# Top-two experts: outputs scaled and added into the residual rows by the scatter; feed-forward norms write each tile once

## The chip, the cores and the metric

The kernel runs on one core of one Trainium2 chip. The metric is the device time in microseconds. One execution was profiled; three more give the median that is shown.

## What is computed

A residual stream x of 4096 tokens by 256 columns goes through six sub-layers. Each feed-forward layer is added with weight one half to its input:

```python
x = x + 0.5 * _L0_ffn_ref(_layernorm(x), ...)   # switch: one expert of 8, capacity 256
x = x + _L0_attn_ref(_layernorm(x), ...)        # linear attention
x = x + 0.5 * _L0_ffn_ref(_layernorm(x), ...)
x = x + 0.5 * _L1_ffn_ref(_layernorm(x), ...)   # top two of 8 experts, capacity 640
x = x + _L1_attn_ref(_layernorm(x), ...)        # causal softmax attention
x = x + 0.5 * _L1_ffn_ref(_layernorm(x), ...)
```

The top-two layer sends each token to its two likeliest experts, scales what each returns by the token's normalised weight for it, and adds the two; a token that finds an expert full gets nothing from that one:

```python
disp = zeros((E, capacity + 1, D)).at[se, pos].set(xf[st])[:, :capacity]
eo = einsum('ecf,efd->ecd', silu(disp @ wg) * (disp @ wu), wd)
contrib = eo[se, min(pos, capacity - 1)] * (sw * keep)[:, None]
out = zeros_like(xf).at[st].add(contrib)
```

## The kernel before

x lies in SBUF (`m.x`) as 32 tiles of 128 tokens by 256 columns. The work is a sequence of stages. In each, every engine runs its own list of instructions with semaphores between them; at the end (lines 43 to 47) all engines meet, SP clears the stage's semaphores, and the next stage begins. A feed-forward layer (`ffn`) is three stages, run for `switch_a`, `switch_b`, `top2_a` and `top2_b` (`top_a`, `top_b` in the trace).

`route_stage`: DVE takes the statistics of the tiles (line 125), and `norm_loop_dve` then normalises each tile twice (line 184): once into a ring `tile` that PE transposes, once into `m.xn`. PE (`norm_loop_pe`, line 225) transposes tile t+2 in two halves into PSUM, and for tile t multiplies the transposed tile with the router's weights (line 408): 128 rows by 32 columns stationary, output in one of four groups of 32 partitions by the tile's number. ACT copies the transposed tile out of PSUM (line 203) and, once for four tiles, the router's products (line 389). DVE's first instruction of a tile waits for the transposes of the tile eight before. PE works tile by tile: two transposes, two matrix products, and so on; each of these f32 instructions is two in the trace. After eight turned-back transposes (line 415) DVE forms the logits (line 452 or 454), and a long chain on DVE (softmax, the choice of experts, for the top two a search of thresholds, places, and tables of one-hot rows) ends with `m.fetch` (which token each expert slot holds) and `m.place` (the row of `expert_outs` where its output goes; row T + token for a token's second expert). Meanwhile SP stores `m.xn` to DRAM as `tokens`, for the switch layers also to `expert_outs`; in `switch_a` it then stores four 1 MB pieces of zeros to the second half of `expert_outs` (line 364).

`experts_stage`: POOL gathers the rows of an expert by indirect DMA (line 926: two DMAs of 128 rows for a switch expert, five for a top-two expert) and scatters its outputs (line 943). PE transposes the rows and does the products, in f32 split in two parts; ACT and DVE evacuate and split. DVE copies each output tile from PSUM to `yo` (line 889, for top two a plain copy). POOL's list for expert e is: wait for the scatter of e-2, gather e+2, scatter e.

`combine_stage`: SP fetches `expert_outs` in pieces of 1 MB (line 966; four for a switch layer, eight for a top-two layer) and DVE multiplies each tile with its gate and adds it to `m.x` (line 984: 32 or 64 instructions). In `top2_b` SP also stores each finished quarter to `out` (line 972).

After `top2_a` comes `norm_and_values_stage` of the causal attention, which takes the statistics of `m.x` (line 125), normalises, transposes and projects with `wv`, loaded by SP at its start (line 1027).

Of the kernel before, what the change touches and what calls it, by code (L numbers as in the profile page):

```python
# [14 lines left out]
ALU = mybir.AluOpType  # L15
# [51 lines left out]
def make_constants(nc, ctx):  # L67
# [12 lines left out]
    m.pool_dma = [ctx.enter_context(nc.semaphore(f"pool_dma{n}")) for n in range(4)]  # L80
# [86 lines left out]
def norm_buffers(nc, ctx, name):  # L167
    def sb(n, shape, dt=F32):
        return ctx.enter_context(nc.sbuf_tensor(f"{name}_{n}", shape, dt))

    return NormBuffers(
        stats=sb("stats", [P, NT, 6]), mean=sb("mean", [P, NT]), var=sb("var", [P, NT]),
        rstd=sb("rstd", [P, NT]), t0=sb("t0", [P, NT]), t1=sb("t1", [P, NT]),
        tile=sb("tile", [P, RING, D]), xT=sb("xT", [P, XR, D]))


def norm_loop_dve(nc, dve, s, m, b):

    with dve.Fori(0, NT // RING) as g:
        for j in range(RING):  # L180
            t = g * RING + j
            dve.wait_ge(s.transposed, t + 1)
            for out, sem in ((b.tile[:, j, :], s.normed), (m.xn[:, t, :], s.kept)):
                nc.vector.tensor_scalar(out, m.x[:, t, :], b.mean[:, bass.ds(t, 1)], b.rstd[:, bass.ds(t, 1)],
                                        ALU.subtract, ALU.mult).then_inc(sem, 1)


def norm_loop_act(nc, act, s, b, psT, keeps_turned=False, extra=None):
# [7 lines left out]
    def tiles(g, first):  # L196
        for j in range(RING):
# [3 lines left out]
            if keeps_turned:  # L201
                act.wait_ge(s.kept, t + (RING + 1 - XR))
            nc.scalar.copy(b.xT[:, j % XR], psT[:, j % XR, 0:D]).then_inc(s.xT_ready, 1)
            if extra and j == RING // 2 - 1 and not first:
                extra(g - 1, 1)
            if extra and j == RING - 1:
                extra(g, 0)

    tiles(0, True)
    with act.Fori(1, NT // RING) as g:  # L210
        tiles(g, False)
    if extra:
        extra(NT // RING - 1, 1)
# [55 lines left out]
def route_stage(nc, m, w, top2, x_in):  # L269
# [10 lines left out]
    with ExitStack() as ctx:  # L280
# [3 lines left out]
        b = norm_buffers(nc, ctx, name)  # L284
# [20 lines left out]
        zeros = sb("zeros", [P, FETCH, D]) if first else None  # L305
# [14 lines left out]
        psP, psS = psC[:, 0], psC[:, 1]  # L320
        psB = psT[:, 1:4, 0:NT * E]
# [5 lines left out]
        with stage(nc, name, NORM_SEMS + " w_in made step to_exp exped asked counted asked_bit "  # L327
                                         "counted_bit bit_step hot table_made stored zeroed w_padded read turned_back x_in0 x_in1 x_in2 x_in3") as (block, s):
# [16 lines left out]
            def _(sp):  # L345
# [6 lines left out]
                copies = [m.tokens] if top2 else [m.tokens, m.outs[0:T, :]]  # L352
                for f in range(NT // FETCH):
                    tiles = slice(f * FETCH, (f + 1) * FETCH)
                    rows = slice(f * FETCH * P, (f + 1) * FETCH * P)
                    sp.wait_ge(s.kept, (f + 1) * FETCH)
# [3 lines left out]
                if first:  # L360
                    sp.wait_ge(s.zeroed, 1)
                    for f in range(NT // FETCH):
                        rows = slice(T + f * FETCH * P, T + (f + 1) * FETCH * P)
                        sp.dma_start(m.outs[rows, :].rearrange("(t p) d -> p t d", p=P), zeros[:])\
                            .then_inc(s.stored, 16)
                sp.wait_ge(s.stored, 16 * (NT // FETCH) * (len(copies) + (1 if first else 0)))

            @block.gpsimd
            def _(pool):
# [7 lines left out]
                if first:  # L377
                    pool.memset(zeros[:], 0.0).then_inc(s.zeroed, 1)
# [7 lines left out]
            def _(act):  # L386
                def logits_out(g, half):
                    act.wait_ge(s.projected, g * RING + (4 * half + 4 + XR))
                    nc.scalar.copy(turned[:, bass.ds(g * (RING // 4) + half, 1), :],
                                   psR[:, half:half + 1, 0:P]).then_inc(s.read, 1)  # L390

                norm_loop_act(nc, act, s, b, psT, extra=logits_out)
# [1941 lines left out]
```

## Time and profile before

| | |
|---|---|
| median of 3 runs | 3999.22 us (3997.93 to 4008.24) |
| the profiled execution | 3996.7 us, of which its span 3994.9 us |
| PE busy | 3254.8 us, 81% of the span |
| DVE busy | 2681.8 us, 67% |
| ACT busy | 2010.2 us, 50% |
| POOL busy | 427.1 us, 11% |
| mean TensorE clock that was granted | 0.882 of full |
| moved by DMA | 267.05 MB, 67 GB/s over the span |

The span runs from the first to the last instruction of the profiled execution. A stage begins where the one before it has ended on every engine, so a stage's length adds to the span, and an engine's share of busy time over the whole says little: what counts is the engine or transfer that each stage waits for last.

### The profile page before, as it was taken

What the parts mean: (1) busy time and instruction counts of PE and PEld (TensorE: products, weight loads), DVE (VectorE), ACT (ScalarE), POOL (GpSimd) and SP (SyncE); (2) the same over time, 40 slices, a digit from 0 to 9 for tenths busy, and PEclk for the clock granted to TensorE, in tenths of its full rate; (3) what the DMA queues carried; (4) which work ended last, traced back from release to release, by engine and by line L of the source; (5) the groups of instructions that cost most, each with busy time, mean ns of one, the idle gap of its engine ahead of it and who ended that gap; (6) DMA issues with size and microseconds to landing.
All of it is one profiled execution on the core that took longest, in us unless ns stands there. A gap on an engine that the chain in (4) does not pass through costs nothing. (4 is left out here: it accounts for less than half of the span.)

```text
span 3994.9 us, 80720 instructions
## 1 busy us (share of the span) xinstructions
PE 3254.8 (81%) x29466; PEld 2103.1 (53%) x29466; DVE 2681.8 (67%) x4349; ACT 2010.2 (50%) x4173; POOL 427.1 (11%) x508
## 2 busy tenths in 40 slices
PE   3958799639429995769999999999999999529994
PEld 2932588529219995423444444444444444319994
DVE  5656245667665555578878888888888772665554
ACT  2726244218104442206777777677777768204441
POOL 1310011303002210300000000000000000012210
PEclk7979799869759998868989999999999999759997
DMA  7414777234213222240001000100000000113223
GB/s 234 154 58 130 83 80 83 24 133 170 87 41 110 102 93 98 110 136 2 18 10 26 18 18 11 26 18 18 13 20 10 6 6 2 43 47 116 96 88 138
DMA packets 221704, 267.05 MB, mean 67 GB/s; under 512 B 19456, under 2 KB 181120, under 8 KB 221184
## 3 DMA queue, kind: packets, MB, share of 16 engines
q1 hardware_dynamic: 210688, 234.01, 22.2%
q0 software_dynamic: 10752, 29.37, 2.1%
q8 instruction: 183, 3.00, 0.3%
q14 instruction: 81, 0.66, 0.1%
HBM read 184.40 MB, written 78.91 MB: 66 GB/s over the span
## 5 line engine op out<-in xcount | busy, mean ns | idle before, releaser
L1791 DVE TENSOR_REDUCE attn_pmax<-attn_psS 128x2 f32<-128x1024 f32 (+3 forms) x1152 | 1289.0, 1135 | 223.1 <-PE attn_psS L1685 133.5
L1769 ACT ACTIVATE attn_prob<-attn_psS 128x512 f32<-128x512 f32 (+3 forms) x2304 | 1167.1, 562 | 497.4 <-PE attn_psS L1704 373.1
L1729 PE MATMUL attn_psO<-attn_prob,causal_values 128*17 128x256 f32 (+2 forms) x8464 | 684.1, 396 | 15.0 <-ACT attn_oT L1775 15.0
L1679 PE MATMUL attn_psS<-causal_K,causal_Q 50*128 50x512 f32 (+3 forms) x2304 | 587.0, 504 | 61.1 <-DVE attn_pmax L1791 47.0
L1704 PE MATMUL attn_psS<-causal_Q,causal_K 50*128 50x512 f32 (+3 forms) x2304 | 511.4, 435 | 19.5 <-ACT attn_prob L1769 17.4
L1679 PEld LDWEIGHTS attn_psS<-causal_K,causal_Q 50*128 50x128 f32 x2304 | 232.6, 194 | 521.9 <-issue 336.7
L1704 PEld LDWEIGHTS attn_psS<-causal_Q,causal_K 50*128 50x128 f32 x2304 | 244.9, 191 | 107.4 <-ACT attn_prob L1769 58.9
L1729 PEld LDWEIGHTS attn_psO<-attn_prob,causal_values 128*17 128x17 f32 x8464 | 142.1, 96 | 258.1 <-issue 128.3
L1645 POOL MEMSET causal_Q<- 2x1024 f32 x64 | 60.5, 945 | 1509.2 <-PE attn_psS L1710 1464.2
L2186 DVE TENSOR_TENSOR favor_a<-favor_psA,favor_mask 128x512 f32<-128x512 f32 x128 | 82.5, 686 | 140.7 <-PE favor_psA L2006 140.6
L637 PE MATMUL top_b_x_psG<-top_b_x_aTp,top_b_x_w1p 128*128 128x320 f32 x768 | 135.0, 312 | 3.0 <-DVE top_b_x_w1p L840 3.0
L637 PE MATMUL top_a_x_psG<-top_a_x_aTp,top_a_x_w1p 128*128 128x320 f32 x768 | 134.9, 311 | 3.0 <-DVE top_a_x_w1p L840 3.0
L637 PE MATMUL top_b_x_psU<-top_b_x_aTp,top_b_x_w1p 128*128 128x320 f32 x768 | 134.2, 310 | 0.0
L637 PE MATMUL top_a_x_psU<-top_a_x_aTp,top_a_x_w1p 128*128 128x320 f32 x768 | 134.2, 310 | 0.0
L874 DVE TENSOR_TENSOR last_x_normed<-top_b_x_sg,top_b_x_psU 128x320 f32<-128x320 f32 x128 | 62.4, 487 | 105.0 <-ACT top_b_x_sg L802 105.0
L874 DVE TENSOR_TENSOR x_normed<-top_a_x_sg,top_a_x_psU 128x320 f32<-128x320 f32 x128 | 62.3, 487 | 104.8 <-ACT top_a_x_sg L802 104.8
L802 ACT ACTIVATE top_b_x_sg<-top_b_x_psG 128x320 f32<-128x320 f32 x128 | 56.1, 438 | 146.2 <-PE top_b_x_psU L637 145.7
L802 ACT ACTIVATE top_a_x_sg<-top_a_x_psG 128x320 f32<-128x320 f32 x128 | 56.1, 438 | 146.0 <-PE top_a_x_psU L637 145.6
L637 PE MATMUL top_b_x_psY<-top_b_x_w2p,top_b_x_hidp 128*128 128x256 f32 x960 | 121.5, 285 | 0.0
L637 PE MATMUL top_a_x_psY<-top_a_x_w2p,top_a_x_hidp 128*128 128x256 f32 x960 | 121.5, 285 | 0.0
L637 PEld LDWEIGHTS top_b_x_psG<-top_b_x_aTp,top_b_x_w1p 128*128 128x128 f32 x768 | 119.1, 190 | 3.4 <-issue 3.4
L637 PEld LDWEIGHTS top_a_x_psG<-top_a_x_aTp,top_a_x_w1p 128*128 128x128 f32 x768 | 119.1, 190 | 3.4 <-issue 3.4
(624 smaller groups left out, 5063.1 us busy)
## 6 DMA issues: line engine op xcount, KB each, us to landing
x_normed<-in_L_ffn_w SPq DMA_DIRECT2D x32, 1024.0 KB, 6.4
qk_pairs<-causal_split_parts SPq DMA_DIRECT2D x32, 512.0 KB, 2.7
tokens<-x_normed SPq DMA_DIRECT2D x12, 1024.0 KB, 4.5
x_normed<-expert_outs SPq DMA_DIRECT2D x12, 1024.0 KB, 10.4
qk_parts<-favor_split_parts SPq DMA_DIRECT2D x32, 384.0 KB, 2.7
favor_qs<-qk_parts SPq DMA_DIRECT2D x96, 128.0 KB
favor_ks<-qk_parts SPq DMA_DIRECT2D x96, 128.0 KB
causal_Q<-qk_pairs SPq DMA_DIRECT2D x192, 64.0 KB, 2.3
```

What stands on the lines that cost most here:

```text
L637: last = nc.tensor.matmul(out, parts_l[k][sl], parts_r[k][sr], start=(first and k == 0 and i == 0), stop=(final and k == n - 1 and i == 2))
L802: nc.scalar.activation(sg[:, j % 2, :], psG[:, j % 2, 0:W], ACT.Silu).then_inc(s.gated, 1)
L874: nc.vector.tensor_tensor(prod[:, j % PR, :], sg[:, j % 2, :], psU[:, j % 2, 0:W], ALU.mult).then_inc(s.done, 1)
L1645: pool.memset(Q[n % QR][64 * b + MAX_ROW:64 * b + MAX_ROW + 2].bitcast(F32), 0.0)\
L1679: mm = nc.tensor.matmul(psS[:, banks[b], 0:w], Q[n % QR][stack, p, qt * P:(qt + 1) * P], K[stack, ring, p, 0:w], start=True, stop=c < i, s ...
L1704: mm = nc.tensor.matmul(psS[:, banks[b], q0:QB], K[stack, ring, p, k0:k0 + P], Q[n % QR][stack, p, q0:QB], start=True, stop=not diagonal, ...
L1729: mm = nc.tensor.matmul(psO[32 * h:32 * h + DH + 1, q0:q1], V[:, kt, g * G + h, :], prob[:, prob_unit(n, kt) % PR, h, q0:q1], start=first, ...
L1769: nc.scalar.activation(prob[:, k % PR, 2 * p + b, q0:QB], psS[:, banks_of[ev][b], q0:QB], ACT.Exp, scale=DH ** -0.5).then_inc(s.st_done, 1)
L1791: nc.vector.tensor_reduce(pmax[:, n % 2, qt * G + 2 * p:qt * G + 2 * p + 2, c], psS[:, banks_of[ev][0]:banks_of[ev][0] + 2, 0:w], AX.X, AL ...
L2186: nc.vector.tensor_tensor(a[:, 8 * half + b:8 * half + 8:2, :], psA[:, b], bc(mask[:].unsqueeze(1), [P, 4, P]), ALU.mult)\
```

## The change

Four parts.

1. **Norm of all four feed-forward layers.** `route_norm_dve` writes each tile once, into `m.xn`, in 32 unrolled instructions that wait for nothing but the statistics. PE transposes from `m.xn`. It works in groups of four tiles: eight transposes (tiles of group g+1), then the router's products of group g, with the half k outside and the tile j inside, so that consecutive products go to different groups of 32 output partitions. The ring of transposed tiles in SBUF has eight entries instead of four.
2. **No zeros.** `expert_outs` is half as long, and `switch_a` stores no zeros.
3. **Top two, routing.** At the stage's start SP also stores `m.x` to `m.sums` (`expert_outs` in `top2_a`, `out` in `top2_b`), 4 MB. PE transposes the gates once, ACT copies them, SP stores them as a table of 8192 numbers in DRAM. DVE makes one more list, `m.slot` (the token's row without the second half).
4. **Top two, experts and after.** POOL fetches, by five more indirect DMAs of 4 bytes a row for each expert, the gates of its slots; DVE multiplies each output tile with them as it leaves PSUM; POOL scatters with addition into `m.sums`, and before the first scatter of expert e waits until those of e-1 have landed. There is no combine stage. After `top2_a`, `norm_and_values_stage` loads `m.x` from DRAM in four pieces (ahead of `wv` in SP's queue) and takes the statistics as they arrive; `top2_b` ends the kernel.

```diff
+def route_norm_dve(nc, dve, s, m, b):
+    for t in range(NT):
+        nc.vector.tensor_scalar(m.xn[:, t, :], m.x[:, t, :], b.mean[:, t:t + 1], b.rstd[:, t:t + 1],
+                                ALU.subtract, ALU.mult).then_inc(s.normed, 1)
...
+def route_norm_act(nc, act, s, b, psT, xT, psR, turned):
...
+    for four in range(NT // 4):
+        for j in range(4):
+            t = 4 * four + j
+            act.wait_ge(s.transposed, t + 1)
+            if four >= 2:
+                act.wait_ge(s.projected, four - 1)
+            nc.scalar.copy(xT[:, t % RING, :], psT[:, t % XR, 0:D]).then_inc(s.xT_ready, 1)
+        if four:
+            logits_out(four - 1)
+    logits_out(NT // 4 - 1)
...
+def route_norm_pe(nc, pe, s, m, psT, xT, psR, wr):
+    def transposes(t):
+        pe.wait_ge(s.normed, t + 1)
+        if t >= XR:
+            pe.wait_ge(s.xT_ready, t - XR + 1)
+        for k in range(KC):
+            last = nc.tensor.transpose(psT[:, t % XR, k * P:(k + 1) * P], m.xn[:, t, k * P:(k + 1) * P], m.ident[:])
+        last.then_inc(s.transposed, 1)
+    def logits(four):
+        pe.wait_ge(s.xT_ready, 4 * four + 4)
+        if four >= 2:
+            pe.wait_ge(s.read, four - 1)
+        for k in range(KC):
+            for j in range(4):
+                last = nc.tensor.matmul(psR[32 * j:32 * j + 32, four % 2, 0:P], wr[:, k, :],
+                                        xT[:, (4 * four + j) % RING, k * P:(k + 1) * P],
+                                        start=(k == 0), stop=(k == KC - 1), skip_group_check=True)
+        last.then_inc(s.projected, 1)
+    for t in range(4):
+        transposes(t)
+    for four in range(NT // 4):
+        for t in range(4 * four + 4, min(4 * four + 8, NT)):
+            transposes(t)
+        logits(four)
...
@@ route_stage, SP
+                if top2:
+                    for f in range(NT // FETCH):
+                        rows = slice(f * FETCH * P, (f + 1) * FETCH * P)
+                        sp.dma_start(m.sums[rows, :].rearrange("(t p) d -> p t d", p=P),
+                                     m.x[:, f * FETCH:(f + 1) * FETCH, :]).then_inc(s.stored, 16)
...
-                        sp.dma_start(m.outs[rows, :].rearrange("(t p) d -> p t d", p=P), zeros[:])\
-                            .then_inc(s.stored, 16)
...
+                    sp.dma_start(m.gate_table.rearrange("(c q) o -> c (q o)", q=P), gate_rows[:]).then_inc(s.stored, 16)
...
+                if top2:
+                    link(nc.vector.tensor_tensor(m.slot[:], token[:], goes[:], ALU.add))
...
@@ experts_stage, DVE
-                            nc.vector.tensor_copy(yo[h][:, i, :], src).then_inc(s.y_out, 1)
+                            if i == 0:
+                                given, past = gates_in[h]
+                                dve.wait_ge(given, pair * (16 * S) + (past + 16 * S))
+                            nc.vector.tensor_scalar(yo[h][:, i, :], src, gate_of[:, bass.ds(e * S + i, 1)], None,
+                                                    ALU.mult).then_inc(s.y_out, 1)
...
@@ experts_stage, POOL
+                def gates(e):
+                    for i in range(S):
+                        pool.indirect_dma_start(
+                            out=gate_of[:, e * S + i:e * S + i + 1], out_offset=None, in_=m.gate_table,
...
+                    if top2 and e:
+                        added, before = stored[(e - 1) % 2]
+                        pool.wait_ge(added, before + 16 * S * ((e + 1) // 2))
                     for i in range(S):
                         pool.wait_ge(s.y_out, e * S + (i + 3))
...
+                            compute_op=ALU.add if top2 else ALU.bypass).then_inc(in_dram, 16)
+                    if top2 and e + 2 < E:
+                        gates(e + 2)
...
@@ ffn
-        combine_stage(nc, m, w.name + "_combine", top2, out)
+        if not top2:
+            combine_stage(nc, m, w.name + "_combine")
...
@@ norm_and_values_stage, SP
+                for f, arrived in enumerate(arrivals):
+                    rows = slice(f * FETCH * P, (f + 1) * FETCH * P)
+                    sp.dma_start(m.x[:, f * FETCH:(f + 1) * FETCH, :], sums[rows, :].rearrange("(t p) d -> p t d", p=P))\
+                        .then_inc(arrived, 16)
                 sp.dma_start(wv[:], wv_dram.rearrange("(k p) n -> p k n", p=P)).then_inc(s.w_in, 16)
```

The order of PE's instructions in the norm part of `switch_a`'s route stage (`psT` is the PSUM of the transposes, `psR` that of the router's products, `wr` the router's weights), in the kernel before, inside its loop:

```order
-L225 MATMUL switch_a_psT<-ident,switch_a_tile 128x128 x2
-L408 MATMUL switch_a_psR<-switch_a_xT,switch_a_wr 32x128 x2
-L222 REGISTER_ALU
-L225 MATMUL switch_a_psT<-ident,switch_a_tile 128x128 x2
-L405 REGISTER_ALU
-L408 MATMUL switch_a_psR<-switch_a_xT,switch_a_wr 32x128 x2
```

and in the changed kernel, at the start of the stage:

```order
+L431 UNCONDITIONAL_BRANCH
+L212 MATMUL switch_a_psT<-ident,x_normed 128x128 x16
+L221 MATMUL switch_a_psR<-switch_a_xT,switch_a_wr 32x128 x8
+L212 MATMUL switch_a_psT<-ident,x_normed 128x128 x8
+L221 MATMUL switch_a_psR<-switch_a_xT,switch_a_wr 32x128 x8
```

The change of kind, from transpose to product and back, comes once in four tiles instead of once a tile, and there is no loop.

POOL's list in the experts stage of `top2_a` (`top_a_x_a` are gathered rows, `top_a_x_yo` outputs; the semaphores' names are those of earlier stages, which they shared), before:

```order
175 L926 DMA top_a_x_a<-tokens,top_a_fetch 128x256 x10
176 L926 DMA top_a_x_a<-tokens,top_a_fetch 128x256 [waits favor_in_root_ready]
177 L926 DMA top_a_x_a<-tokens,top_a_fetch 128x256 x4
178 L943 DMA expert_outs<-top_a_x_yo,top_a_place 8192x256 [waits favor_split_put3] x5
179 L926 DMA top_a_x_a<-tokens,top_a_fetch 128x256 [waits favor_in_root_ready]
```

and in the changed kernel:

```order
174 L961 DMA top_a_x_a<-tokens,top_a_fetch 128x256 x10
175 L977 MEMSET top_a_x_gate_of 128x40
176 L968 DMA top_a_x_gate_of<-gate_table,top_a_place 128x1 [waits favor_split_taken]
177 L968 DMA top_a_x_gate_of<-gate_table,top_a_place 128x1 x9
178 L961 DMA top_a_x_a<-tokens,top_a_fetch 128x256 [waits favor_split_sum_step]
179 L961 DMA top_a_x_a<-tokens,top_a_fetch 128x256 x4
180 L994 DMA expert_outs<-top_a_x_yo,top_a_slot 4096x256 [waits favor_split_rest1] x5
181 L968 DMA top_a_x_gate_of<-gate_table,top_a_place 128x1 x5
182 L961 DMA top_a_x_a<-tokens,top_a_fetch 128x256 [waits favor_split_sum_step]
183 L961 DMA top_a_x_a<-tokens,top_a_fetch 128x256 x4
184 L994 DMA expert_outs<-top_a_x_yo,top_a_slot 4096x256 [waits favor_split_rest1,pool_dma2]
```

Ten gathers of gates stand between the first gathers of rows and the gather for expert 2, five more behind each expert's scatter, and from expert 1 on the first scatter also waits for the scatters of the expert before.

## Rows read from the trace of the kernel before

**Rows 1.** Busy time by stretches (columns in its first line): top2_a, attention, last combine

```profile
core 0: us, PE busy (x) PEld busy (x) DVE busy (x) ACT busy (x) POOL busy (x), PEclk, DMA share, GB/s
1047.50:1080.30 32.80, 32.27 (x200) 19.15 (x200) 21.80 (x64) 14.17 (x41) 0.00 (x0) 0.92 0.38 128
...
1052.00:1053.00 1.00, 1.00 (x5) 0.35 (x3) 1.00 (x5) 0.00 (x0) 0.00 (x0) 0.54 0.00 0
...
1186.40:1567.70 381.30, 353.23 (x2576) 351.67 (x2576) 203.46 (x416) 167.26 (x379) 81.50 (x80) 0.96 0.27 94
1567.70:1600.50 32.80, 0.00 (x0) 0.00 (x0) 25.77 (x64) 0.00 (x0) 0.00 (x0) 0.50 0.74 256
1775.00:3421.00 1646.00, 1572.58 (x15392) 691.84 (x15392) 1300.74 (x1337) 1187.07 (x2368) 51.02 (x54) 0.95 0.05 13
3957.30:3994.90 37.60, 0.00 (x0) 0.00 (x0) 25.77 (x64) 0.00 (x0) 0.00 (x0) 0.50 0.97 335
```

**Rows 2.** Timeline, top2_a norm: start, length (us), engine, line, [idle before <-releaser]

```profile
1060.96 0.20 PEld L225 LDWEIGHTS top_a_psT<-ident,top_a_tile 128*128 128x128 f32 x2 [0.20 <-issue]
...
1061.33 0.36 PEld L408 LDWEIGHTS top_a_psR<-top_a_xT,top_a_wr 128*32 128x32 f32 x4 [0.17 <-issue]
...
1061.51 0.37 ACT L203 COPY top_a_xT<-top_a_psT 128x256 f32<-128x256 f32 x1 [0.55 <-PE top_a_psT L225]
1061.59 0.41 DVE L184 TENSOR_SCALAR top_a_tile<-x_stream,top_a_mean,top_a_rstd 128x256 f32 x1 [0.19 <-PE top_a_psT L225]
1061.88 0.20 PEld L225 LDWEIGHTS top_a_psT<-ident,top_a_tile 128*128 128x128 f32 x2 [0.20 <-issue]
...
1061.92 0.41 DVE L184 TENSOR_SCALAR x_normed<-x_stream,top_a_mean,top_a_rstd  x1
```

**Rows 3.** Timeline, the same loop: first transposes, a later pair, the logits

```profile
1047.93 1.98 PE L225 MATMUL top_a_psT<-ident,top_a_tile 128*128 128x128 f32 x6 [42.91 <-DVE top_a_tile L184]
...
1050.83 0.69 PE L225 MATMUL top_a_psT<-ident,top_a_tile 128*128 128x128 f32 x2
...
1080.31 0.42 DVE L452 COPY top_a_lg<-top_a_psT 128x256 f32<-128x256 f32 x1 [8.76 <-PE top_a_psT L415]
```

**Rows 4.** Timeline, PE in the linear attention: products into groups of 32 partitions in turn

```profile
580.73 1.08 PE L2026 MATMUL favor_psN<-favor_a,favor_vt 128*32 128x128 f32 x32
581.62 1.06 PE L2029 MATMUL favor_psN<-favor_qfT,favor_state 128*32 128x128 f32 x32
```

**Rows 5.** Timeline, start of switch_a: loads of x and the last statistics

```profile
3.01 6.07 SPq L347 DMA_DIRECT2D x_stream<-in_L_attn_x  x4
...
17.87 2.71 DVE L125 BATCH_NORM_STATS2 switch_a_stats<-x_stream 128x6 f32<-128x256 f32 x8 [0.21 <-DMA x_stream<-in_L_attn_x]
```

**Rows 6.** Timeline, combine of top2_a and the statistics behind it

```profile
1567.71 0.37 SPq L966 DMA_DIRECT2D x_normed<-expert_outs  x1
...
1600.87 10.60 DVE L125 BATCH_NORM_STATS2 causal_norm_stats<-x_stream  x32 [1.40 <-PEq L47]
```

**Rows 7.** Last scatters (switch_a, top2_a), the stage behind switch_a's; median landing

```profile
201.04 0.98 POOL L943 DMA_INDIRECT expert_outs<-switch_a_x_yo,switch_a_place  x1 [1.83 <-DVE switch_a_x_yo L891]
...
208.10 5.65 SPq L966 DMA_DIRECT2D x_normed<-expert_outs  x4
...
1556.82 0.98 POOL L943 DMA_INDIRECT expert_outs<-top_a_x_yo,top_a_place  x1 [1.89 <-DVE top_a_x_yo L889]
...
DMA to landing us min/median/max: 2.4/2.4/6.2
```

**Rows 8.** Timeline, POOL in top2_a: a gather, the first scatters of experts 0 and 1

```profile
1199.03 1.00 POOL L926 DMA_INDIRECT top_a_x_a<-tokens,top_a_fetch  x1 [0.30 <-issue]
...
1241.32 1.04 POOL L943 DMA_INDIRECT expert_outs<-top_a_x_yo,top_a_place  x1 [31.10 <-DVE top_a_x_yo L889]
...
1284.93 1.06 POOL L943 DMA_INDIRECT expert_outs<-top_a_x_yo,top_a_place  x1 [24.85 <-DVE top_a_x_yo L889]
```

**Rows 9.** Timeline, switch_a: the zeros, and DVE's last instruction

```profile
49.16 12.08 SPq L364 DMA_DIRECT2D expert_outs<-switch_a_zeros  x4
...
76.80 0.17 DVE L576 TENSOR_TENSOR switch_a_place<-switch_a_token,switch_a_goes 128x16 uint32<-128x16 f32 x1
```

More of the change, by code:

```diff
@@ L188, in norm_loop_act, with logits_out @@
-def norm_loop_act(nc, act, s, b, psT, keeps_turned=False, extra=None):
+        tile=sb("tile", [P, RING, D]) if ring == XR else None, xT=sb("xT", [P, ring, D]))
+def route_norm_dve(nc, dve, s, m, b):
[3 more added lines that the diff above has]
+def route_norm_act(nc, act, s, b, psT, xT, psR, turned):
     act.wait_ge(s.var_ready, 1)
     nc.scalar.activation(b.rstd[:], b.t1[:], ACT.Sqrt).then_inc(s.root_ready, 1)
-    def tiles(g, first):
+    def logits_out(four):
+        act.wait_ge(s.projected, four + 1)
+        nc.scalar.copy(turned[:, four, :], psR[:, four % 2, 0:P]).then_inc(s.read, 1)
+    for four in range(NT // 4):
[8 more added lines that the diff above has]
+    logits_out(NT // 4 - 1)
@@ L197, in tiles, with norm_loop_act @@
+def norm_loop_act(nc, act, s, b, psT):
+    act.wait_ge(s.var_ready, 1)
+    nc.scalar.activation(b.rstd[:], b.t1[:], ACT.Sqrt).then_inc(s.root_ready, 1)
+    with act.Fori(0, NT // RING) as g:
         for j in range(RING):
@@ L200, in tiles @@
             act.wait_ge(s.projected, t + 1)
-            if keeps_turned:
-                act.wait_ge(s.kept, t + (RING + 1 - XR))
+            act.wait_ge(s.kept, t + (RING + 1 - XR))
             nc.scalar.copy(b.xT[:, j % XR], psT[:, j % XR, 0:D]).then_inc(s.xT_ready, 1)
[L204 to L213, printed above, removed]
 def norm_loop_pe(nc, pe, s, m, b, psT, project):
@@ L304, in route_stage @@
         token, goes = sb("token", [P, NS]), sb("goes", [P, NS])
-        zeros = sb("zeros", [P, FETCH, D]) if first else None
+        choice = sb("choice", [P, NS])
+        gate_rows = sb("gate_rows", [KT, P]) if top2 else None
         count_in = sb("count_in", [P, NT, E], BF16)
@@ L989, in ffn, with _ @@
-def ffn(nc, m, w, top2, x_in=None, out=None):
+    with stage(nc, name, "added " + " ".join(f"in{n}" for n in range(groups))) as (block, s):
+        fetched = s[1:]
+        @block.sync
+        def _(sp):
+            for g in range(groups):
+                rows = slice(g * FETCH * P, (g + 1) * FETCH * P)
+                sp.dma_start(m.xn[:, g * FETCH:(g + 1) * FETCH, :], m.outs[rows, :].rearrange("(t p) d -> p t d", p=P))\
+                    .then_inc(fetched[g], 16)
+        @block.vector
+        def _(dve):
+            for g in range(groups):
+                dve.wait_ge(fetched[g], 16)
+                for t in range(g * FETCH, g * FETCH + FETCH):
+                    nc.vector.scalar_tensor_tensor(
+                        out=m.x[:, t, :], in0=m.xn[:, t, :], scalar=m.gate[0][:, t:t + 1],
+                        in1=m.x[:, t, :], op0=ALU.mult, op1=ALU.add).then_inc(s.added, 1)
@@ L2306, in build @@
             switch("switch_b")
-            top2("top2_a")
+            top2("top2_a", m.outs)
         causal(nc, m, i)
```

144 lines of the change are left out of this document (55 added, 89 removed).

## The prediction

> **What bounds the kernel now.** I began with the page's parts on busy time, which name PE, and then left them: the kernel is a row of stages that do not overlap, so I asked for busy time by stretches. The attention stage takes 1646.0 us with PE at work in 1572.6 of them, and the experts stage of top2_a 381.3 us with PE at work in 353.2 [rows 1]. The change leaves PE's work in both as it is. It acts where PE is idle or slow: the norm loop of the four route stages, 32.8 us each, and the two top-two combine stages, 32.8 and 37.6 us, in which PE does nothing and DVE is busy for 25.8 [rows 1]. All these stand on the path, since each stage waits for the one before.
>
> Then I read the timeline of one norm loop. A tile takes 0.92 us (1060.96 to 1061.88), and PE's weight loads fill it so: 0.20 for the two of the transposes, a pause of 0.17, 0.36 for the four of the products, a pause of 0.20 [rows 2]. So an instruction of either kind is worth about 0.10 or 0.09 us, and 0.37 of 0.92 us goes into changing from one kind to the other. ACT's copy lasts 0.37 us and had been waiting 0.55; DVE starts its two norms 0.33 us apart and then waits for PE [rows 2]. PE is the pace, and its pauses are a good part of it.
>
> **The norm loop, part by part.** DVE now issues 32 norms, 0.33 us apart by the same rows, 10.6 us in all. PE's work in a group of four tiles is eight transpose instructions (8 x 0.10 = 0.80), two pauses (0.37) and sixteen product instructions. What these cost when they go to four groups of output partitions in turn is seen in the linear attention, where 32 such instructions start within 0.89 us (580.73 to 581.62) of the next 32 [rows 4], 0.028 each: 0.45 us for sixteen. A group is then 1.62 us, or 0.40 a tile. ACT has four copies and one small one in it, at most 4 x 0.37 + 0.27 = 1.75 if nothing of them overlapped; in the linear flow of the trace such copies start closer than they last, so I leave PE the pace.
>
> The start is slower. PE's granted clock is low, 1.2 GHz, before the loop, and in the microsecond from 1052.0 it averages 0.54 of full [rows 1], so it rises to 2.4 GHz at about 1052.9, 5.0 us after PE's first transpose at 1047.93 [rows 3]. Until then an instruction takes about twice as long (a pair lasts 0.69 instead of 0.44 us [rows 3]). Sixteen transposes at 0.20 (3.2), pauses (0.4) and the first sixteen products (0.9) fill 4.5 us and end near 1052.5. Then six groups of 1.62 (9.7) and the last products (0.6) end at 1062.9. From the last product to the logits on DVE took 1.1 us before and does so again: 1064.0, against 1080.31 [rows 3]. That is 16.3 us; I take **15.5**, leaving 0.1 a group for semaphores between PE and ACT. The bounds: at best DVE's 10.6 us set the pace (about 19 saved), at worst the products do not overlap at all, 16 x 0.09 = 1.44 a group and 2.61 a group in all, which saves 8.3. The row of the linear attention has the same shape (128 x 32 stationary, 128 columns moving, f32), so I stay near the good end. Four layers: **62.0 us**.
>
> Here a rule speaks against the estimate. The pauses of 0.17 and 0.20 us are what the row shows at a change between a 128-column and a 32-column stationary tile. The Trainium skill, TensorEngine Tiling (Array Packing), Key Properties, says that a change of tiling mode drains the TensorEngine while tiles of one mode run side by side. If a drain behind sixteen overlapped products cost a tenth of a microsecond more than the pauses seen, 16 changes would add 1.6 us a layer and the sum would come out 6 us later, near 3886.
>
> **Stores under the route stage.** switch_a's stage has the last of its zeros issued from 49.16 for 12.1 us, and DVE ends at 76.97 [rows 9]. DVE would now end near 61.5. With the zeros gone, eight stores of 1 MB are left; the loads of x show about 3 us for 1 MB (four from 3.01, the last arriving at 17.87 [rows 5]), so from about 27 they end near 51 and land soon after: hidden, with 5 to 10 us to spare. Had the zeros stayed, twelve would end near 63, and the last would be late. For the top-two layers the four stores of x go out at the stage's start and the four of tokens follow; the stage lasts over 130 us. The gate table, its transpose and one copy lie beside DVE's chain. DVE's chain itself gains one small instruction, 0.2 us a layer: 0.4.
>
> **top2_a without combine.** Before, the combine's first fetch was issued at 1567.71 and the statistics behind it ended at 1611.47 [rows 6]: 43.8 us. Now the stage begins with the four loads of x, as switch_a does, where first issue to last statistic is 17.57 us (3.01 to 20.58 [rows 5]). Gain **26.2**. The load of wv stands behind x in SP's queue: by the same rates it lands about 18 us after the start, and PE needs it at about 21, so it is covered by some 3 us.
>
> **top2_b without combine.** The stage from 3957.3 to the end goes: **37.6** [rows 1].
>
> **POOL and the scatters.** An indirect DMA costs POOL 1.3 us (1.00 and a pause of 0.30 [rows 8]). Ten gate gathers behind 1200.03 are 13 us; the gates of expert 0 are needed just before its first scatter at 1241.32, and the gather for expert 2 moves back by 13 us, where its rows are needed after expert 1's products, some 60 us later. Later, five more per expert are 6.5 us in a pause of 24.85 [rows 8]. All hidden. DVE's copy from PSUM becomes a multiplication; such an instruction lasts 0.41 us [rows 2], and DVE is busy in only 203 of 381 us [rows 1]: nothing. The new wait for the scatters of e-1 meets scatters that were issued over 30 us before.
>
> No row shows an adding scatter. The plain one lands in 2.4 us (most 6.2) [rows 7]. The lower end is no difference; the upper, by the nearest rows, is the slowest plain one, +3.8 us. I take +1.5, nearer the usual landing, for the last scatter of each top-two layer: 3.0. The Trainium skill, DMA: Bandwidth & Descriptors, Latency and other measured facts, gives HBM's latency as 0.2 us, up to 2 under load; one more read by that figure would be an estimate of +0.4 to +4 for both layers, and the sum would lie between 3877 and 3881.
>
> Then the end of the stage. From the end of the last scatter's issue to the next stage's first DMA took 6.1 us in switch_a (202.02 to 208.10) and 9.9 in top2_a (1557.80 to 1567.71) [rows 7]. I do not know why; the one difference I see is 32 against 80 indirect DMAs. If it grows with them, 40 more cost 3.2; if not, nothing. I take 1.6, twice: 3.2.
>
> **The sum.** 62.0 + 26.2 + 37.6 - 0.4 - 3.0 - 3.2 = 119.2 us less. The profiled execution took 3996.7 us, span 3994.9; that gives 3877.5. The median is 2.5 us above that execution, so I forecast **3880.0**. Changes under 0.3%, 12 us, a measurement of this kernel hardly tells from none.
>
> **The rivals.**
> - *The products do not overlap* in this loop (two instructions of one product follow each other in one group of partitions; or ACT and PE hand over slowly). For: nobody has run this loop. Against: [rows 4]. Four layers save 8.3 instead of 15.5: 3909. Chance 0.10.
> - *The scatters' tails are long*: adding scatters that land 10 us later at both ends, nothing else: 3900. For: each reads and writes DRAM. Against: 128 KB is little. Chance 0.08.
> - *The adding scatters pace the experts.* They pass one after another, and the next expert's may not start before they land. An expert takes 43.6 us (1241.32 to 1284.93 [rows 8]) for five, so up to 8.7 us each is free. At 10.2 us each the 16 experts lose 119 us and the whole gain is gone; at 12 they lose 16 x 16.4 = 262: 4142, slower. The plain one takes 2.4, so it would need more than four times that. Chance 0.03.
> - *Only the combines pay*, because stores, unrolled code or the clock hold the norm loop as it was: 3942. Against: no row shows PE waiting for DVE or for DMA in it. Chance 0.04.
> - Some mixture ends within 12 us of before: 0.02.
>
> **The numbers.** The forecast's own case has 0.73. Its low end takes DVE's pace in the norms (-13) and no price for the tails (-6): about 3862. The high end takes in the rivals at 3900 and 3909 with the upper prices of the tails: 3918. Left out are the last three, and some of the edges. Faster by over 0.3%: 0.95; within: 0.02; slower: 0.03.
>
> **What would show it.** The norm loop of each route stage takes 16 to 18 us from first transpose to logits, with PE's products about 0.03 us apart. switch_a's DVE chain ends near 61. After top2_a the last statistic ends about 17.6 us behind the stage's first load, and PE does not wait for wv. An expert still takes 43.6 us. No stage follows the experts of top2_b. I am wrong if an expert takes longer, if DVE waits for gates, or if the time behind the last scatter exceeds 15 us.

## The result

The changed kernel takes 3866.41 us (median of 4 runs, 3864.05 to 3880.73) against 4003.73 for the one before on the same chip: ratio 0.9665, 95% interval [0.9635, 0.9694], so faster by 3.1 to 3.7%. The forecast was 3880.0, 13.6 us too high, within its range. The profiled execution took 3866.74 us with a span of 3865.0, 129.9 under the 3994.9 before; the sum had said 119.2.

### The profile after

The timeline of TensorE in top2_a's norm loop (start, length in us, engine, line, out<-in, number of instructions), with the weight loads of one group among them, then DVE:

```profile
1005.37 3.65 PE L212 MATMUL top_a_psT<-ident,x_normed 128*128 128x128 f32 x16 [42.75 <-DVE x_normed L180]
1008.95 0.82 PE L221 MATMUL top_a_psR<-top_a_xT,top_a_wr 128*32 128x128 f32 x16
1009.70 1.09 PE L212 MATMUL top_a_psT<-ident,x_normed 128*128 128x128 f32 x8
...
1011.30 0.86 PEld L212 LDWEIGHTS top_a_psT<-ident,x_normed 128*128 128x128 f32 x8 [0.20 <-DVE x_normed L180]
1012.32 0.38 PEld L221 LDWEIGHTS top_a_psR<-top_a_xT,top_a_wr 128*32 128x32 f32 x16 [0.17 <-ACT top_a_xT L199]
1012.89 0.86 PEld L212 LDWEIGHTS top_a_psT<-ident,x_normed 128*128 128x128 f32 x8 [0.20 <-DVE x_normed L180]
```

```profile
1004.81 10.42 DVE L180 TENSOR_SCALAR x_normed<-x_stream,top_a_mean,top_a_rstd 128x256 f32<-128x256 f32 x32
1021.20 0.42 DVE L477 COPY top_a_lg<-top_a_psT 128x256 f32<-128x256 f32 x1 [5.96 <-PE top_a_psT L438]
```

These answer to [rows 2, 3]. Four tiles take 1.60 us (1011.30 to 1012.89), 0.40 a tile in place of 0.92. The pauses are still 0.17 and 0.20, but there are two for four tiles, and between them lie sixteen products 0.024 us apart. From the first transpose to the logits it is 15.8 us (1005.37 to 1021.20) against 32.4 [rows 3]; in the other three layers 16.3, 16.2 and 16.7. The first group is slower, since TensorE's granted clock is still low in it (the columns of [rows 1]; the clock is the third number from the end):

```profile
1007.00:1009.00 2.00, 2.00 (x14) 1.67 (x16) 2.00 (x7) 1.78 (x5) 0.00 (x0) 0.50 0.29 98
1009.00:1010.00 1.00, 1.00 (x20) 0.77 (x20) 1.00 (x5) 0.52 (x2) 0.00 (x0) 0.81 1.02 348
1010.00:1011.00 1.00, 1.00 (x20) 0.83 (x22) 1.00 (x5) 0.94 (x5) 0.00 (x0) 1.00 1.02 318
```

The seam behind top2_a, in the timeline of SP, POOL and DVE, answers to [rows 5 to 7]:

```profile
1497.13 1.55 POOL L994 DMA_INDIRECT expert_outs<-top_a_x_yo,top_a_slot  x1 [1.33 <-DVE top_a_x_yo L923]
1506.45 5.52 SPq L1073 DMA_DIRECT2D x_stream<-expert_outs  x4
...
1512.02 3.08 SPq L1075 DMA_DIRECT2D causal_norm_wv<-in_L_attn_WV  x1
...
1521.14 2.71 DVE L125 BATCH_NORM_STATS2 causal_norm_stats<-x_stream 128x6 f32<-128x256 f32 x8 [0.28 <-DMA x_stream<-expert_outs]
```

From the first load to the last statistic it is 17.4 us (1506.45 to 1523.85). TensorE's first product with wv starts at 1528.92 and had waited 0.16 for ACT, not for the load. And the next stage starts 9.32 us behind the start of the last scatter, not later than before (10.89 [rows 7]) but earlier. What POOL does there stands in its queue, at line 43, where a stage ends (instruction, count, shortest/median/longest duration in ns, first and last start in us); before, then after:

```profile
L43 POOLq COMPARE_BRANCH  x1: 43/43/43, 1559.3 to 1559.3; - x1
L43 POOLq DRAIN  x1: 6581/6581/6581, 1559.5 to 1559.5; - x1
```

```profile
L43 POOLq COMPARE_BRANCH  x1: 41/41/41, 1501.1 to 1501.1; - x1
L43 POOLq DRAIN  x1: 3513/3513/3513, 1501.2 to 1501.2; - x1
```

The branch stands behind POOL's wait for its last scatter, so that one has landed 2.5 us after its start before, and 4.0 after. Then POOL drains: 6.58 us before, 3.51 after, and every other engine waits for it at the block's end. I had read the whole stretch as one unexplained tail.

### Where the time went

At the same instruction of both programs the changed kernel is ahead by some lead (its start before minus its start after). The table shows by how much the lead grows in each stretch:

| stretch | shorter by, us | forecast |
|---|---|---|
| four route stages (15.8, 16.7, 17.1, 15.9) | 65.5 | 61.6 |
| experts | 0.4 | 0 |
| last scatter of top2_a to the last statistic behind it | 27.9 | 26.2 - 3.1 = 23.1 |
| last scatter of top2_b to the end | 39.1 | 37.6 - 3.1 = 34.5 |
| linear attention, unchanged code | 9.3 | 0 |
| split and causal attention, unchanged code | -12.5 | 0 |

The first four sum to 132.9. The last two are not the change: the same code takes other times in each execution, and they go with TensorE's granted clock. Here are stretches of the attention in three executions of different kernels (the columns of [rows 1]; the kernel before, one with plain scatters, one with twenty more gathers):

```profile
1655.20:3422.00 1766.80, 1661.64 (x15600) 729.57 (x15600) 1367.63 (x1409) 1207.10 (x2401) 83.62 (x73) 0.93 0.09 26
```

```profile
1566.70:3307.50 1740.80, 1633.96 (x15600) 722.21 (x15600) 1367.04 (x1409) 1206.81 (x2401) 84.21 (x75) 0.95 0.09 27
```

```profile
1652.80:3448.50 1795.70, 1690.86 (x15600) 736.04 (x15600) 1368.58 (x1409) 1206.90 (x2401) 84.22 (x75) 0.91 0.09 26
```

The instructions are as many; at a mean clock of 0.95, 0.93 and 0.91 they take 1741, 1767 and 1796 us. That is up to 55 us between executions, against the 12 that I had called the measurement's limit. Nor does it take different kernels: the kernel before alone, on one chip, took 3987.8 us at a mean clock of 0.887 and 4026.3 at 0.874. Why the clock differs is open. So for each experiment I also give the **rest**: its span less the linear attention (load of favor_pt to load of favor_norm_gamma) and less split and causal attention (second load of causal_split_w to load of top_b_wr). It is 1854.2 before (3994.9 - 373.0 - 1767.7) and 1721.1 after (3865.0 - 363.7 - 1780.2), and is uncertain by some 2 us: the switch layers' experts alone take 127.6 to 129.2 us (load of the first bias to first load of the combine) in kernels that leave them as they are.

### The profile page after: what moved, and what is told of

The parts are those of the page before. It is cut to its first block and busy times, and to the rows that moved or that the text cites. A ratio compares the mean times of both kernels' runs of the same rounds, so it can differ in the third digit from the quotient of the medians.

```text
span 3865.0 us, 79949 instructions
## 1 busy us (share of the span) xinstructions
PE 3192.4 (83%) x29468; PEld 2073.3 (54%) x29468; DVE 2590.9 (67%) x4095; ACT 2006.4 (52%) x4175; POOL 566.8 (15%) x589
```

## The experiments

### The norm loop alone

Into the kernel before, route_norm_dve, route_norm_act and route_norm_pe were put, with a ring of eight for xT; its zeros, scatters and combines stay.

```
-                norm_loop_dve(nc, dve, s, m, b)
+                route_norm_dve(nc, dve, s, m, b)
...
-                    sp.wait_ge(s.kept, (f + 1) * FETCH)
+                    sp.wait_ge(s.normed, (f + 1) * FETCH)
```

> The kernel before with nothing changed but the norm loop of its four route stages, which is the changed kernel's; the zeros, the rows of both choices and both top-two combines stay. My account of the changed kernel's trace: the four loops give 15.8, 16.7, 17.1 and 15.9 us, 65.5 together, whatever follows them, so this kernel is 62 to 66 us under the one before (near 3935 against 3999), and first transpose to logits takes 15.8 to 16.7 us in each. The last zeros in switch_a are now late, which may give back 1 to 4 us of it. Rival: the loops owe part of it to the stages around them (no combine ahead, fewer stores beside), and then this gives well under 55 us.

Ratio 0.9779 [0.9716, 0.9841], so faster, though whether by 2% is open; rest 1791.8: 62.4 us less. The 65.5 are there without the stages around, but for what the zeros take back: the load of the first expert's bias in switch_a, at 80.34 before and 64.73 in the changed kernel, is at 68.66, so 11.7 of 15.6 are gained there. From this kernel to the changed one the rest falls by another 70.7 us; the two seams give 67.0 of it (27.9 and 39.1) and the zeros 3.9.

### Zeros kept

```
+                if first:
+                    sp.wait_ge(s.zeroed, 1)
+                    for f in range(NT // FETCH):
+                        rows = slice(f * FETCH * P, (f + 1) * FETCH * P)
+                        sp.dma_start(m.spare[rows, :].rearrange("(t p) d -> p t d", p=P), zeros[:])\
+                            .then_inc(s.stored, 16)
```

> The changed kernel, but switch_a still stores its four blocks of zeros, 1 MB each, behind the others (to rows of DRAM that nobody reads). The prediction held that the last would be late: the stores before them are now issued by 45.4, four more take 12.1 us of issue and 6.4 to land, 63 to 64, against the end of DVE's chain at 61.2; the first load of the next stage comes 1 to 4 us later than 63.8 from the stage's start. Rival: the stage end is DVE's and covers them, no difference. Only the trace can tell this apart, not the time.

In that execution, of 9685.9 us, TensorE's instructions lasted two to three times as long in most stages, though the granted clock in the record is full. Why is open, and nothing else is read from it. The same kernel once more:

> The same kernel as zeros_kept, since TensorE ran at half its speed or less nearly everywhere in that execution. To be read only up to the first load of the experts' stage of switch_a, 63.79 us from the start in the changed kernel. With the new norm loop alone and the zeros of the kernel before, the load of the experts' first bias was issued at 68.66 against 64.73, so I expect 3 to 5 us here too. Rival, that DVE's chain covers them: under 0.5 us.

SP's timeline in it:

```profile
45.55 11.95 SPq L407 DMA_DIRECT2D spare_rows<-switch_a_zeros  x4
...
68.97 0.59 SPq L712 DMA_DIRECT2D switch_a_x_b1r<-in_L_ffn_b  x1
```

The load of the bias is 4.2 us later than in the changed kernel (rest 1724.8, +3.7), while DVE's chain ends at 61.5, against 61.2 there. The prediction had said in passing that the last zeros would be late; it is so, and dropping them is the part of the change that lets switch_a have its whole gain.

### The order of the products

```
-        for k in range(KC):
-            for j in range(4):
+        for j in range(4):
+            for k in range(KC):
                 last = nc.tensor.matmul(psR[32 * j:32 * j + 32, four % 2, 0:P], wr[:, k, :],
```

> The changed kernel, but with the sixteen products of a group issued tile by tile (both products of one tile to one group of 32 output partitions, then the next tile) instead of each to another group in turn. My theory, that the cheapness of the products comes from neighbours in different groups of partitions running side by side: half of the neighbours now share a group, and if those cost the 0.09 us that they cost before, a group of four tiles gains between 8 and 16 times 0.065 us, 0.5 to 1.0 us, so four layers of eight groups are 16 to 32 us slower, 3882 to 3898. Rival, that fewer changes between transposes and products and DVE's single write are the whole gain: nothing changes, 3866, and the products stay under 0.03 us apart.

Ratio 0.9645 [0.9586, 0.9703], against 0.9665 for the changed kernel; rest 1722.4 against 1721.1. The weight loads of a group's products, in its timeline:

```profile
31.92 0.40 PEld L221 LDWEIGHTS switch_a_psR<-switch_a_xT,switch_a_wr 128*32 128x32 f32 x16 [0.17 <-ACT switch_a_xT L199]
32.51 0.86 PEld L212 LDWEIGHTS switch_a_psT<-ident,x_normed 128*128 128x128 f32 x8 [0.20 <-DVE x_normed L180]
```

They take 0.40 us instead of 0.38. So the theory fell that neighbours in the queue must go to different groups of partitions. Whether the groups matter at all was then open, so they were taken away.

### One group of partitions

```
-                last = nc.tensor.matmul(psR[32 * j:32 * j + 32, four % 2, 0:P], wr[:, k, :],
+                last = nc.tensor.matmul(psR[0:32, four % 2, j * P:(j + 1) * P], wr[:, k, :],
```

A further change, not shown, has DVE clear the PSUM of the products ahead of the loop.

> The changed kernel, but all sixteen products of a group go to the same 32 output partitions (four tiles side by side in the columns of the bank), so three quarters of the logits are lost and tokens are routed otherwise; only the norm loops are to be read. Issued tile by tile, the products had stayed 0.025 us apart, which the order of issue therefore does not decide. Theory: what decides is that the four chains of accumulation lie in different groups of partitions and run at once; in one group an instruction costs 0.09 us as in the kernel before, sixteen take about 1.44, and a group of four tiles takes 2.6 us instead of 1.60, so 7 us more from first norm to logits in each layer (about 24 instead of 16.9). Rival: the 0.36 us before was the price of one burst behind a change from transposes, however many products are in it; then sixteen take 0.4 us again and the loop stays at 16.9.

```profile
34.25 1.67 PEld L221 LDWEIGHTS switch_a_psR<-switch_a_xT,switch_a_wr 128*32 128x32 f32 x16 [0.17 <-ACT switch_a_xT L199]
36.12 0.85 PEld L212 LDWEIGHTS switch_a_psT<-ident,x_normed 128*128 128x128 f32 x8 [0.20 <-issue]
37.14 1.67 PEld L221 LDWEIGHTS switch_a_psR<-switch_a_xT,switch_a_wr 128*32 128x32 f32 x16 [0.17 <-ACT switch_a_xT L199]
```

Sixteen products in one group take 1.67 us, 0.104 each, and four tiles 2.89 (34.25 to 37.14); first norm to logits in switch_a is 26.6 us instead of 16.9. Of the 0.52 us a tile that the new loop gains (0.92 to 0.40), 0.32 is thus lost with the four groups (0.72 a tile) and 0.20 stays, by the fewer changes of kind and what else the new loop does. So the four groups of partitions do make the products cheap, in whatever order they are issued. The Trainium skill, TensorEngine Tiling (Array Packing), Key Properties, says that different tiles load and multiply in parallel, and the trace agrees.

### Two norms a tile

```
+        if t >= 2:
+            dve.wait_ge(s.kept, t - 1)
...
                                 ALU.subtract, ALU.mult).then_inc(s.normed, 1)
+        nc.vector.tensor_scalar(b.t_again[:, t % 2, :], m.x[:, t, :], b.mean[:, t:t + 1], b.rstd[:, t:t + 1],
+                                ALU.subtract, ALU.mult).then_inc(s.kept, 1)
```

> The changed kernel, but DVE writes each normed tile a second time, to a scratch tile that nobody reads. My theory: DVE now has two instructions 0.33 us apart for each tile, 0.66 us or 2.6 a group against PE's 1.60, so DVE sets the pace: 32 x 0.66 = 21 us and some 2 behind it from first norm to logits, in place of 16.9, so 6 us a layer and 24 in all, 3890; that would say that writing each tile once is needed for most of the gain, since the loop before took 32.8 for other reasons. Rival: the second write fills DVE's pauses and costs nothing, 3866.

Ratio 0.9716 [0.9658, 0.9774], rest 1749.5, +28.4. Its timeline in switch_a:

```profile
34.48 0.41 DVE L183 TENSOR_SCALAR x_normed<-x_stream,switch_a_mean,switch_a_rstd 128x256 f32<-128x256 f32 x1
34.81 0.40 DVE L185 TENSOR_SCALAR switch_a_t_again<-x_stream,switch_a_mean,switch_a_rstd 128x256 f32<-128x256 f32 x1
...
36.88 0.20 PEld L217 LDWEIGHTS switch_a_psT<-ident,x_normed 128*128 128x128 f32 x2 [0.45 <-DVE x_normed L183]
```

DVE never pauses, and TensorE waits up to 0.45 us for a tile: DVE is the pace, at 0.65 a tile, and first norm to logits in switch_a is 23.2 us instead of 16.9. Of the 65.5 us, 28 hang on writing each tile once, though the second write was no limit in the loop before.

### What the drain waits for

Five kernels answer this, each executed once, so that their drains and rests are compared and not their whole times. The first overwrites in place of adding:

```
-                            compute_op=ALU.add if top2 else ALU.bypass).then_inc(in_dram, 16)
+                            compute_op=ALU.bypass).then_inc(in_dram, 16)
```

> The changed kernel with its scatters overwriting the residual rows instead of adding to them, so the output lacks the residual and one of the two choices. What is at stake is the wait at the end of the experts' stage: POOL's drain there takes 6.58 us in the kernel before (40 gathers, 40 plain scatters), 2.66 in the switch layers (16 and 16), and 3.51 in the changed kernel (80 gathers, 40 adding scatters). Theory A: it grows by 0.082 us with each plain indirect DMA of the stage, and an adding one clears what is pending: here, with 120 plain ones, 9.9 us. Theory B: it depends on the scatters alone, 0.165 us for each plain one and less for an adding one: 6.6 us. Both: a scatter's issue on POOL falls from 1.55 to 0.98 us. If instead the drain stays at 3.5, what shortened it has nothing to do with adding. In either case an expert still takes 43.6 us.

The second is the kernel before, where `again(e)` gathers the five blocks of expert e once more, into a tile that nobody reads, ahead of its scatters:

```
+                    if top2:
+                        again(e)
                     for i in range(S):
                         pool.wait_ge(s.y_out, e * S + (i + 3))
```

> The kernel before with forty more indirect gathers of 128 rows in each top-two experts stage, into a scratch tile that nobody reads, issued ahead of each expert's scatters. By theory A POOL's drain at the stage's end grows from 6.58 to 9.9 us, by theory B it stays at 6.6. The experts stay at 43.6 us each, since POOL has 25 us of pause in each.

The third and fourth are the changed kernel without the gathers of gates (memset to 1.0, the calls of gates(...) and DVE's wait for them dropped), with adding and with plain scatters. The fifth is the kernel before with twenty more gathers (again(e) for e >= 4 only):

> The changed kernel without its gate gathers: every gate is 1, so the output has the experts' outputs unweighted. What is at stake is POOL's drain at the end of the top-two experts. Measured so far: 6.58 us with 40 gathers and 40 plain scatters, 2.91 with 80 and 40 plain, 3.51 with 80 and 40 adding, 3.72 with 80 (all of full rows) and 40 plain; so neither theory of the last runs stands. Theory C: what is pending grows by about 0.08 us with each indirect DMA and is cleared once on the way when some 75 to 85 are pending; then 80 of them leave either the full 6.6 to 7.2 us or almost nothing, whether they add or not. Theory D: adding alone shortens it, by whatever path; then it is 3.5 or less. By C the changed kernel owes its shorter end to the gate gathers, not to adding.

> The changed kernel without gate gathers and with scatters that overwrite, so the output lacks the gates, the residual and one of the two choices; its top-two experts now issue what those of the kernel before do. Both theories give that kernel's 6.58 us of drain; another number would say that something else of the changed kernel sets it. With no_gates beside it, it gives the price of adding by itself: what the landing of the last scatter takes more (first estimate: some 1 us with the longer issue), with the same number of DMAs.

> The kernel before with twenty more gathers in each top-two experts stage instead of forty, in its last four experts. Theory C (cleared once when some 75 to 85 are pending): 100 leave 15 to 25, 1.2 to 2.1 us of drain. If the end falls evenly with the number of gathers between 80 and 120 it is near 5.1 us, and C is wrong; if only the plain number counts up to a higher limit, 8.2 us.

POOL's queue at the end of top2_a in each, in that order: plain_scatter, before_more_gathers, no_gates, plain_no_gates, before_20_more.

```profile
L43 POOLq DRAIN  x1: 2906/2906/2906, 1500.4 to 1500.4; - x1
```

```profile
L43 POOLq DRAIN  x1: 3722/3722/3722, 1556.0 to 1556.0; - x1
```

```profile
L43 POOLq DRAIN  x1: 4330/4330/4330, 1502.7 to 1502.7; - x1
```

```profile
L43 POOLq DRAIN  x1: 6581/6581/6581, 1502.9 to 1502.9; - x1
```

```profile
L43 POOLq DRAIN  x1: 8214/8214/8214, 1555.2 to 1555.2; - x1
```

| kernel | indirect DMAs of the stage | drain, us | rest, us |
|---|---|---|---|
| any, switch layer | 16 gathers, 16 plain scatters | 2.67 | |
| before | 40, 40 plain | 6.58 | 1854.2 |
| norms_only | 40, 40 plain | 6.58 | 1791.8 |
| plain_no_gates | 40, 40 plain | 6.58 | 1725.7 |
| before_20_more | 60, 40 plain | 8.21 | 1857.0 |
| no_gates | 40, 40 adding | 4.33 | 1724.2 |
| before_more_gathers | 80, 40 plain | 3.72 | 1848.5 |
| plain_scatter | 80 (40 of them gates), 40 plain | 2.91 | 1718.0 |
| changed | 80 (40 of them gates), 40 adding | 3.51 | 1721.1 |

Three things are shown. From 32 to 100 plain DMAs the drain is 0.082 us for each: 2.67, 6.58, 8.21. With 120 it is short, plain or not. And what adding does depends on the number: with 80 DMAs it takes 2.25 us off the drain (6.58 to 4.33), with 120 it adds 0.60 (2.91 to 3.51). So every theory stated fell at least in part: A, which said 9.9 us, and B, which said 6.6, by the 2.91 and 3.72 of the two kernels with 120 plain ones; D (3.5 or less) by 4.33; C (cleared at 75 to 85) by 4.33, which is neither nearly all nor almost nothing, and by 8.21 with 100.

What shortens the drain on the way to 120 **stays open**. The trace of plain_scatter shows one thing that may belong to it, at the fourth scatter of expert 6 (of 0 to 7), the 114th of the stage's 120 DMAs:

```profile
1449.22 0.98 POOL L994 DMA_INDIRECT expert_outs<-top_a_x_yo,top_a_slot  x1 [2.07 <-DVE top_a_x_yo L923]
1451.05 0.48 DVE L923 TENSOR_SCALAR top_a_x_yo<-top_a_x_psY,top_a_x_gate_of 128x256 f32<-128x256 f32 x1
1454.41 0.98 POOL L994 DMA_INDIRECT expert_outs<-top_a_x_yo,top_a_slot  x1 [4.22 <-DVE top_a_x_yo L923]
```

Its output was ready at 1451.53, and POOL starts the scatter 2.88 us later; behind the output ahead of it (ready at 1448.44) it was 0.78. (The row names DVE as the releaser, since the next output was ready at 1454.41 too; a scatter that had waited for it would start 0.78 us behind it.) The changed kernel has the same pause at the same DMA (1.81 us in place of 0.77), and no_gates one before its last scatter (1.47). The kernels with 80 and 100 plain DMAs show none of over 0.9 us in top2_a, and before_more_gathers neither, though the pauses of some 18 us and more ahead of an expert's scatters could hide one. That the pause is a clearing of what is pending is not shown.

In the changed kernel the forecast's +1.6 was -3.07, and it can't be split between the gathers of gates and adding: adding first gives -2.25 and then -0.82 for the gathers (6.58, 4.33, 3.51), the gathers first give -3.67 and then +0.60 for adding (6.58, 2.91, 3.51). The rests follow the drains: before_more_gathers is 5.7 under the kernel before, for two drains 2.86 shorter; before_20_more 2.8 over it, for two 1.63 longer.

The same runs price the adding scatter. Its issue on POOL is 1.55 us against 0.98, and the wait for its landing ends 3.9 to 4.0 us after its start against 2.4 to 2.5.

### Warming TensorE

Transposes of the identity, which nobody reads, stand ahead of each loop: 84, and in switch_a 36 behind the last load of x.

```
+    for n in range(warm):
+        nc.tensor.transpose(psT[:, n % XR, 0:P], m.ident[:], m.ident[:])
     for t in range(4):
         transposes(t)
```

> The changed kernel with transposes of the identity that nobody reads ahead of the route stages' norm loops (84, in switch_a 36, while DVE works on the statistics), so that TensorE should be at its full clock when the first normed tile comes. In the changed kernel the first sixteen transposes and products take 4.6 us where later groups take 1.0 and 0.6. If they start at full speed, DVE's norms, 0.33 us apart, and the groups of 1.60 us set the pace: first norm to logits 14.5 to 15.5 us in place of 16.4 to 17.3, so 1.5 to 2.5 us in each layer, 6 to 10 in all, near 3858. Rival: nothing, because ACT's copies or the semaphores pace the start, or the clock falls back in the pause; then 3866. Such a size is below what the time of the whole kernel tells; the trace decides.

Ratio 0.9669 [0.9638, 0.9699], against 0.9665 for the changed kernel; its timeline in top2_a:

```profile
991.64 11.83 PE L227 MATMUL top_a_psT<-ident 128*128 128x128 f32 x84 [30.14 <-DMA top_a_wr<-in_L_ffn_router_w]
1004.32 2.71 PE L212 MATMUL top_a_psT<-ident,x_normed 128*128 128x128 f32 x16 [0.85 <-DVE x_normed L180]
1006.96 0.64 PE L221 MATMUL top_a_psR<-top_a_xT,top_a_wr 128*32 128x128 f32 x16
```

The first sixteen transposes take 2.71 us instead of 3.65, and the first norm to logits is 15.2 us in all four layers, from 16.9, 16.7, 16.4 and 17.3: 6.6 us less in the loops, as expected. The rest is 1718.5, only 2.6 less; the switch layers' experts took 1 us longer each, within what they do in other kernels. So this version can't be told from the changed kernel by its time; the loops' gain is seen in the trace alone.

## Why the prediction was right, and where it was off

- **The bound.** That TensorE paced the loop held, and norms_only gives the loops' gain alone. That the changes between transposes and products are a good part of its time held too, but they are only half of the gain: the pauses fell from 0.37 to 0.09 us a tile, and the products from 0.36 to 0.10. By one_group, which changes kind as seldom and still takes 0.72 us a tile, 0.32 of the 0.52 us hang on the groups of partitions.
- **The group of four tiles.** Forecast 1.62, measured 1.60, the products 0.024 apart for 0.028. The 0.8 us a layer that I kept for handing over between PE and ACT was not needed, and the logits came at 15.8 to 16.7 us, at and under the low end of 16 to 18: 65.5 instead of 61.6 for the four stages. The reason given for the cheap products, that they go to the groups "in turn", was half right: the groups count, the turns don't. The rival that the products do not overlap fell with these times, and the reason it named, neighbours in one group, with tile_by_tile.
- **The drain at a change of kind.** I had weighed that a drain behind overlapped products might cost 0.1 us more, 1.6 us a layer. The pauses stayed 0.17 and 0.20 with sixteen products between them: no more than before.
- **Clock.** In top2_a the mean granted clock is 0.50 up to 1009.0, 0.81 in the microsecond from there and 1.00 behind it, so it went from 1.2 to 2.4 GHz about 1009.4, 4 us after the first transpose; I had put 5.
- **Stores.** DVE's chain in switch_a ends at 61.2, forecast 61.5; the eight stores are hidden, and the zeros would not have been.
- **top2_a without combine.** 26.4 for 26.2; 17.4 us from first load to last statistic for 17.57.
- **Landing of the adding scatter.** +1.5 was taken and +1.5 measured, from 2.5 to 4.0 us behind its start. No row had shown it; the value was chosen between 0 and 3.8, so that it fits so well is partly luck. Of the 1.5, 0.57 is POOL's longer issue and 0.9 the landing behind it. The Trainium skill, DMA: Bandwidth & Descriptors, Latency and other measured facts, puts the latency of HBM at 0.2 us, up to 2 under load; the 0.9 lies between, but no run shows that it is one more read.
- **The stage's exit: the term that was mis-sized, with the wrong sign.** The two cases of [rows 7], 6.1 and 9.9 us, were rightly laid to 32 and 80 indirect DMAs. But the growth was drawn on to 120, where the drain is shorter again: -3.07 each instead of +1.6. That is 9.3 us in all of the 13.7 by which the change's own gain exceeded the sum; the loops are another 3.9.
- **POOL and DVE.** An adding scatter's 1.55 us of issue and the multiply's 0.484 against the copy's 0.424 were not in the sum and cost nothing: an expert still takes 43.6 us (scatters at 1225.35 and 1268.99). The rivals of long tails and of scatters that pace the experts fell: the last scatter landed 1.5 us later, not 10, and an expert did not get longer.
- **The total.** 132.9 us of gain met attention stages that took 3.2 more in this execution, so the profiled time came a little nearer to the forecast than the change's own gain; that is luck.

## What to carry over

Where TensorE changes between wide transposes and narrow products, batch several tiles for each change and let their products go to different groups of output partitions; then see which engine had its slack in the old pace, as DVE did here. Ask a stage's end by its own instructions before giving it a price: a tail that looks like a landing can be a drain. And where long unchanged stages follow the granted clock, compare stage by stage between the same instructions, not totals.

## Not expected of the hardware

- POOL's drain behind indirect DMAs: 0.082 us for each plain one from 32 to 100; 4.33 us instead of 6.58 behind 80 of which 40 add; 2.9 to 3.7 us in the three kernels with 120. Forty gathers that nobody needs made the kernel before 5.7 us shorter in its rest.
- Sixteen products 128 x 32 by 128 columns, f32: 0.38 to 0.40 us in four groups of partitions in either order, 1.67 in one.
- Unchanged attention code took 1741 to 1809 us over these kernels, and the kernel before, on one chip, 3988 to 4026 us as its mean clock went from 0.887 to 0.874.
